# Two transformer layers on one core: experts on rows sorted through HBM, scores unsplit in row halves

## The chip, the cores and the metric

The kernel runs on one core of a Trainium2 chip. The metric is the device time of one execution in microseconds, lower is better. A core has five engines with instruction queues of their own: TensorE (PE, matmuls and transposes), VectorE (DVE), ScalarE (ACT), GpSimd (POOL) and SyncE (SP, which here only starts transfers). Each queue runs strictly in order; engines wait for each other through semaphores.

## What is computed

The input is 8 batches of 256 rows of 128 numbers. Four blocks follow one another, each as `x = layernorm(x + block(x))`:

1. attention with 16 query heads, 4 key/value heads of 64 and rotary positions, then the output projection Wo;
2. a 128 x 128 linear layer on rows and weights rounded to a 6-bit grid in blocks of 32;
3. attention inside segments of 64 rows (8 heads) plus attention among the segments' means (4 heads);
4. a router and 8 experts. The reference is

```python
logits = tokens @ Wr + br
probs = jax.nn.softmax(logits, axis=-1)
expert = jnp.argmax(probs, axis=-1)
max_prob = jnp.take_along_axis(probs, expert[:, None], axis=-1)
h = jax.nn.relu(jnp.einsum('td,edh->teh', tokens, W1) + b1[None])     # D=128, H=256, E=8
y = jnp.einsum('teh,ehd->ted', h, W2) + b2[None]
out = jnp.take_along_axis(y, expert[:, None, None], axis=1)[:, 0, :]
return (out * max_prob).reshape(x.shape)
```

Only one expert's result of a row is used.

## The kernel before

Each engine has an order written out as text (PE_ORDER, ACT_ORDER, DVE_ORDER, POOL_ORDER): a list of steps such as `S.6'`. The letter names the step, the number its part, and the ticks how many batches back it works: none is the newest batch, `'` the one before it, `''` the one before that. `sweep` runs such a list once a turn: three turns written out (batches 0, 1, 2), a loop for batches 3 to 7, and two last turns in which steps of missing batches fall out. So three batches are in work at a time, and one turn is one batch's worth of everything.

The attention steps. `X` transposes the rows, `K`, `Q` and `V` project them with split weights: a number is cut in a high and a low part (type fp32r), and three fp32r matmuls stand for one of full precision. `krt`, `qrt` on DVE and `krope`, `qrope` on POOL apply the rotary positions. ACT then writes the high part of the queries (`qhi`, into tile qs) and of the keys (`khi`), DVE the low part (`qlo`, L1185, and `klo`, L1171); high and low part of a head lie in the two halves of the 128 rows. `S.c` computes the scores of one head with four fp32r matmuls (L662 and L663: two row tiles of 128, each with khi and klo) into one half of the PSUM tile pS; it waits for the exponentials of the head two before. `max`, `exp`, `rsums` and `norm` (POOL) make the softmax, `Peven` and `Podd` transpose the probabilities through pP, `O` multiplies with V (L690, column halves), `f_Wo` is the output projection (L705).

Steps with `f_` are the rest of layer 0 (LayerNorm statistics, 6-bit rounding, its linear layer), steps with `t_` are layer 1. `t_route` finds the expert of each row and 1/sum of the exponentials, the gate. The experts are dense: for each of 8 experts `t_up.e` runs eight fp32r matmuls of 256 columns for all 256 rows (L829 to L832; rows of other experts get a bias of -2^100, so that the relu makes them zero), ACT writes the relu (`t_hid`, L1003), and `t_down.e` adds four fp32 matmuls to one sum in PSUM (L841). `t_moe` transposes that sum back, `t_stats.3` and `t_norm.3` are the last LayerNorm, and SP stores the batch.

`f_stats`, `t_stats` on POOL raise the variance to -1/2 between DVE's statistics and DVE's normalise step (L507, tile rstd).

Of the kernel before, what the change touches and what calls it, by code (L numbers as in the profile page):

```python
# [25 lines left out]
F32R = mybir.dt.float32r  # L26
ALU = mybir.AluOpType
# [23 lines left out]

C_COS = 0
# [8 lines left out]
C_COLS = C_PART + 2  # L61


def constants():
# [16 lines left out]
    c[:2 * E, C_PART + 1:C_PART + 2] = row >= E  # L81
    return c
# [5 lines left out]
    V.0' S.6' t_x2T.0'' Peven.1' Q.5' S.7' w.0' w.1' t_QK.0'' O.0' Podd.1' Q.6' S.8' Peven.2' t_V.0'' S.9'  # L88
    w.2' w.3' Q.7' Podd.2' t_SL.1'' O.1' X.0 Peven.3' S.10' S.11' w.4' w.5' t_SL.0'' Podd.3' O.2' t_Gp.0''
    S.12' Peven.4' O.3' t_SG.0'' S.13' w.6' w.7' Podd.4' t_PL.0'' K.0 S.14' Peven.5' t_OL.0'' S.15' w.8' w.9'  # L90
    Podd.5' t_oLT.0'' O.4' Peven.6' t_Y3.0'' O.5' Podd.6' K.1 Peven.7' O.6' t_x3T.0'' Podd.7' Q.0 t_LG.0''
    O.7' f_Wo.0' t_1hot.0'' f_Wo.1' t_up.0'' Q.1 t_up.1'' t_down.0'' t_up.2'' t_down.1'' t_up.3'' S.0
# [13 lines left out]
    rsums.2' t_means.0'' qrt.5' max.7' w.0' qlo.4' t_kL.0'' qrt.6' rsums.3' max.8' max.9' qlo.5' qrt.7'
    t_vL.0'' t_sL.1'' rsums.4' max.10' max.11' qlo.6' t_sL.0'' t_G.0'' max.12' rsums.5' t_sG.0'' xTlo.0 qlo.7'
    max.13' t_softG.0'' max.14' rsums.6' t_oL.0'' max.15' rsums.7' krt.0 w.5' t_stats.2'' w.6' t_norm.2''
    krt.1 w.7' t_x3lo.0'' w.8' t_route.0'' qrt.0 w.1' t_route.1'' klo.0 w.9' f_stats.0' f_norm.0' f_quant.0'
    qlo.0 f_quant.1' qrt.1 f_quant.2' max.0 max.1 qlo.1 qrt.2 rsums.0 max.2 max.3 qlo.2 qrt.3 f_stats.1' max.4  # L110
# [27 lines left out]

def two_layers(nc, const, x, Wq, Wkv, Wo, bo, wf, bf, wil, bil, wol, bol, wig, big, wog, bog,
               Wr, br, W1, b1, W2, b2, out):  # L140
# [11 lines left out]
    with ctx:  # L152
# [9 lines left out]
        far = cst[0:2 * E, C_FAR:C_FAR + E]  # L162
        is_hi, is_lo = cst[0:2 * E, C_PART:C_PART + 1], cst[0:2 * E, C_PART + 1:C_PART + 2]
# [69 lines left out]
        xa = [sb(f"xa{i}", [P, TT, D]) for i in range(2)]  # L233
# [39 lines left out]
        hot = sb("hot", [P, TT, E])  # L273
        hmax = sb("hmax", [P, TT])
# [4 lines left out]
        fin = sb("fin", [P, TT, D])  # L279

# [38 lines left out]
        khi_ready = sem("khi_ready")  # L319
        klo_ready = sem("klo_ready")  # L320
# [3 lines left out]
        qhi_ready = sem("qhi_ready")  # L324
        qlo_ready = sem("qlo_ready")
# [67 lines left out]
        gate_ready = sem("gate_ready")  # L393
        HTp_ready = sem("HTp_ready")
# [13 lines left out]
        def sweep(eng, order, step):  # L408
# [11 lines left out]
            with eng.Fori(3, B) as i:  # L420
                turn(i, i - 1, i - 2)
            turn(None, B - 1, B - 2)
            turn(None, None, B - 1)
# [26 lines left out]
        def _(sp):  # L450
# [30 lines left out]
            for b in range(B - 3, B):  # L481
                store(b)
# [861 lines left out]
```

## Time and profile before

| what | value |
| --- | --- |
| time, median of 3 runs | 624.6 us (624.07 to 625.3) |
| the profiled execution | 625.12 us, of it 623.2 us from the first to the last instruction |
| busy, share of the span | PE 537.5 us (86%), DVE 481.5 (77%), ACT 380.4 (61%), POOL 233.4 (37%) |
| mean granted TensorE clock | 0.963 of full speed |
| transfers | 8.37 MB in 12347 packets, nearly all in the first 30 us |

How to read the rows below. A line of the timeline holds the start in us, the duration in us, the engine, the line of the kernel, the operation, the tiles (output <- inputs), the shape and the number of instructions merged in it; a bracket gives the idle time before and who ended it. Matmuls overlap, so the spacing of starts is their cost and the duration includes a tail. A line of the groups by line holds the same, then after the bar the busy time in us and the mean duration in ns, and after the second bar the idle time ahead of them and what ended it. A line of the windows holds the stretch, its length, the busy time of PE, weight loads, DVE, ACT and POOL with the number of instructions, the granted clock, the share of the DMA engines and GB/s.

### The profile page before, as it was taken

To read this page: it belongs to the slowest core of one execution; us is meant where nothing else is said; L and a number is where in the kernel's file an instruction comes from. 1 tells how busy PE (TensorE), PEld (TensorE's weight loads), DVE (VectorE), ACT (ScalarE), POOL (GpSimd) and SP (SyncE) were. 2 spreads that over 40 slices of the span, in tenths; PEclk is the share of its full clock that TensorE was granted. 3 is DMA by queue.
4 is the path that set the end of the run, shared out by engine and by line. 5 is a ranking of instruction groups with operands and counts; after the bars stand their busy time and mean duration, and the time that the engine had idled before them with its cause. 6 is when DMAs were issued, how large, how long until landed. Compare 5 with 4: busy or idle time off the path is not lost.

```text
span 623.2 us, 13051 instructions
## 1 busy us (share of the span) xinstructions
PE 537.5 (86%) x3978; PEld 434.6 (70%) x3978; DVE 481.5 (77%) x1175; ACT 380.4 (61%) x1085; POOL 233.4 (37%) x220
## 2 busy tenths in 40 slices
PE   2677767999989998999999998999899999897576
PEld 1665555679768885778767885788677876685464
DVE  3696999969997799868996899769996899645311
ACT  3579436874777476955777377755786477721221
POOL 2354345443535145333544254424433353411000
PEclk9999959999999999999999999999999999998659
DMA  6500000000000000000000000000000000000000
GB/s 171 165 2 1 18 1 2 1 19 1 8 2 18 3 0 8 0 17 0 8 0 17 0 0 8 0 17 0 8 0 8 0 9 1 2 1 9 1 0 8
DMA packets 12347, 8.37 MB, mean 13 GB/s; under 512 B 1014, under 2 KB 11420, under 8 KB 12316
## 3 DMA queue, kind: packets, MB, share of 16 engines
q1 hardware_dynamic: 12316, 7.99, 4.5%
q8 instruction: 16, 0.26, 0.2%
q14 instruction: 15, 0.12, 0.1%
HBM read 6.94 MB, written 1.05 MB: 13 GB/s over the span
## 4 chain that ended last, share of the span: by engine, by line
PE 32%; DVE 29%; issue 27%; ACT 6%; POOL 4%; DVEq 1%; DMA 1%; SPq 0%; POOLq 0%; ACTq 0%
DVE qs L1185 6%; PE pO L690 5%; PE pP L676 5%; PE pS L662 4%; DVE qrt L1178 3%; DVE negmax L1194 3%; PE pS L663 3%; ACT khi L910 2%; PE pT L841 2%; ACT probs L929 2%; PE pT L745 2%; DVE xa L1140 1%; DVE klo L1171 1%; PE pT L776 1%; PE pQ L590 1%
## 5 line engine op out<-in xcount | busy, mean ns | idle before, releaser
L539 POOL TENSOR_TENSOR probs<-probs,rsums 128x1024 f32<-128x1024 f32 x64 | 121.3, 1895 | 77.6 <-DVE rsums L1201 77.4
L929 ACT ACTIVATE probs<-pS,negmax 128x256 f32<-128x256 f32 x256 | 119.6, 478 | 28.3 <-DVE negmax L1194 26.9
L1185 DVE TENSOR_TENSOR qs<-qrope,qs 64x256 fp32r<-64x256 f32 x128 | 95.5, 746 | 7.1 <-ACT qs L918 2.5
L662 PE MATMUL pS<-khi,qs 128*128 128x256 f32 x256 | 78.6, 329 | 21.3 <-DVE qs L1185 16.5
L534 POOL TENSOR_TENSOR qrope<-qrt 128x256 f32<-128x256 f32 x64 | 48.2, 754 | 126.4 <-DVE qrt L1178 126.3
L1194 DVE TENSOR_REDUCE negmax<-pS 128x2 f32<-128x512 f32 x128 | 85.2, 681 | 6.1 <-PE pS L663 3.9
L937 ACT ACTIVATE probsT<-pP 128x512 f32<-128x512 f32 x128 | 76.9, 601 | 16.1 <-PE pP L676 13.6
L1003 ACT ACTIVATE hid<-pT 128x512 f32<-128x512 f32 x64 | 38.3, 599 | 75.1 <-PE pT L832 75.1
L676 PE MATMUL pP<-cst,probs 128*128 128x128 f32 x512 | 79.1, 277 | 3.6 <-ACT probsT L937 2.7
L918 ACT ACTIVATE qs<-qrope 64x256 fp32r<-64x256 f32 x128 | 52.9, 413 | 35.3 <-POOL qrope L534 33.1
L662 PEld LDWEIGHTS pS<-khi,qs 128*128 128x128 f32 x256 | 50.7, 198 | 33.6 <-issue 26.4
L507 POOL TENSOR_TENSOR rstd<-var,epow 128x2 f32<-128x2 f32 x32 | 22.4, 699 | 136.2 <-DVE var L1124 136.2
L676 PEld LDWEIGHTS pP<-cst,probs 128*128 128x128 f32 x512 | 57.5, 141 | 22.2 <-issue 21.1
L690 PE MATMUL pO<-probsT,V 128*64 128x256 f32 x512 | 69.0, 390 | 1.5 <-ACT oT L943 1.2
L663 PE MATMUL pS<-klo,qs 128*128 128x256 f32 x256 | 69.0, 292 | 0.0
L841 PE MATMUL pT<-hid,w 128*128 128x256 f32 x256 | 66.4, 383 | 0.0
L590 PE MATMUL pQ<-xT_hi,wq_hi 128*128 128x256 f32 x128 | 42.4, 331 | 14.2 <-DVE qrt L1178 13.2
L929 ACT ACTIVATION_READ_ACCUMULATOR probs<-pS,negmax 128x1 f32 x256 | 53.1, 207 | 0.0
L663 PEld LDWEIGHTS pS<-klo,qs 128*128 128x128 f32 x256 | 51.2, 200 | 0.3
L1178 DVE TENSOR_TENSOR qrt<-pQ,cst 128x512 f32<-128x512 f32 x64 | 44.0, 688 | 5.1 <-PE pQ L592 2.1
L690 PEld LDWEIGHTS pO<-probsT,V 128*64 128x64 f32 x512 | 31.7, 136 | 23.0 <-issue 11.2
L841 PEld LDWEIGHTS pT<-hid,w 128*128 128x128 f32 x256 | 44.3, 191 | 4.0 <-ACT hid L1003 0.5
(201 smaller groups left out, 1184.4 us busy)
## 6 DMA issues: line engine op xcount, KB each, us to landing
x_in<-in_L_attn_x SPq DMA_DIRECT2D x8, 128.0 KB, 2.3
w<-in_L_ffn_W SPq DMA_DIRECT2D x1, 1024.0 KB
x_res<-in_L_attn_x SPq DMA_DIRECT2D x8, 128.0 KB, 2.0
out<-fin SPq DMA_DIRECT2D x8, 128.0 KB, 1.8
wq<-in_L_attn_Wq SPq DMA_DIRECT2D x1, 512.0 KB, 4.5
wo<-in_L_attn_Wo SPq DMA_DIRECT2D x1, 512.0 KB
wkv<-in_L_attn_Wkv SPq DMA_DIRECT2D x1, 256.0 KB, 3.3
cst<-in_constants SPq DMA_DIRECT2D x1, 256.0 KB, 3.5
```

Of the source, the lines that this page charges most:

```text
L539: g.tensor_tensor(probs[:, c % 2], probs[:, c % 2], rsums[:, c % 2, :].unsqueeze(2).to_broadcast([P, 2 * TT, N]), ALU.mult).then_inc(probs ...
L662: mm(o, q, khi[:, kv, :], start=True, stop=False)
L663: last = mm(o, q, klo[:, kv, :], start=False, stop=True)
L676: last = tr(pP[:, kt * N + t * P:kt * N + (t + 1) * P], probs[:, c % 2, h * TT + t, kt * P:(kt + 1) * P], ident)
L690: last = mm(pO[h * DH:(h + 1) * DH, 0:N], V[:, kt, kv * DH:(kv + 1) * DH], probsT[:, c % 2, h, kt * N:(kt + 1) * N], start=(kt == 0), stop ...
L841: last = mm(o, w2[:, c, j, :], hid[:, c % 2, j, :], start=False, stop=(c == E - 1 and j == HC - 1))
L918: s.activation(qs[h * DH:(h + 1) * DH, c % 2, h, :], qrope[h * DH:(h + 1) * DH, c % 2, :], ACT.Copy).then_inc(qhi_ready, 1)
L929: s.activation(probs[:, pair % 2, k, :], pS[:, h, t * N:(t + 1) * N], ACT.Exp, bias=negmax[:, pair % 2, k:k + 1], accum_out=psums[:, pair ...
L937: s.activation(probsT[:, c % 2, h, :], pP[:], ACT.Copy).then_inc((pTeven_ready, pTodd_ready)[h], 1)
L1178: v.tensor_tensor(qrt[:, c % 2, :], pQ[:].rearrange("p a c -> p (a c)"), cossin, ALU.mult).then_inc(qrt_ready, 1)
L1185: v.tensor_tensor(qs[(1 - h) * DH:(2 - h) * DH, c % 2, h, :], qrope[h * DH:(h + 1) * DH, c % 2, :], qs[h * DH:(h + 1) * DH, c % 2, h, :], ...
L1194: v.tensor_reduce(negmax[:, pair % 2, h * TT:(h + 1) * TT], pS[:, h, :].rearrange("p (t k) -> p t k", k=N), AX.X, ALU.max, negate=True).th ...
```

## The change

**Experts of seven batches.** Batches 0 to 6 lose t_1hot, t_up, t_hid, t_down, t_moe, t_stats.3 and t_norm.3 from the turns; only batch 7 keeps them. Instead each of these batches counts, with four small matmuls (`t_pos`), how many rows of the same expert stand before each row, and DVE turns that into a row number in an HBM buffer with a region for each expert (`t_slot`; `base` keeps how far each region is filled). POOL sends the 256 rows there (`t_scatter`, two indirect transfers a batch): 128 numbers, the gate, and the row's place in the output. Ahead of that ACT fills the whole buffer (8 x 1920 rows of 528 bytes) with rows that point nowhere (`empty`, at the end of turn 1).

**The tail.** The turn lists are replaced at the end by four written tails (PE_TAIL, ACT_TAIL, DVE_TAIL, POOL_TAIL), which hold what is left of batches 6 and 7 and, between the steps of batch 7, the sorted rows. DVE makes a table of 22 blocks of 128 rows, each of one expert (`z_table`, twelve small steps); SP reads the block numbers and loads the blocks; TensorE reads each block's expert number into a register and addresses the weights with it. A pair of blocks goes through `z_T` (transposes), `z_hi` and `z_lo` (split), `z_up` (eight fp32r matmuls, rows stationary, weights moving), `z_relu`, `z_hT` and `z_hTs` (transposes of the hidden rows), `z_down`, `z_stats`, `z_rstd`, `z_norm` and `z_out`, two indirect transfers on POOL to the rows' places in the output.

**Scores.** The split of queries and keys goes away. ACT copies the rotated keys in full fp32 (`kd`), each key head in both halves of the rows; `S.c` now does a pair of heads: four fp32 matmuls of 64 rows, head 0 on the upper and head 1 on the lower half, straight from qrope. qhi, qlo, klo fall away. S waits for both exponentials of the pair before.

**Orders.** All four lists are new. f_xdT and f_F move to the next turn; POOL's turns are written out instead of looped.

The diff, cut to its core:

```diff
+SORTED = B - 1
+SLOTS = SORTED * N // P
+REGION = (SLOTS + 1) * P
+ROW = D + 4
+
+ZBLK = SLOTS + E - 1
+ZPAIRS = (ZBLK + 1) // 2
+ZALL = 2 * ZPAIRS
...
+    Q.5' w.0' Peven.1' O.0' S.3' Podd.1' w.1' f_xdT.0'' Q.6' w.2' f_F.0'' Peven.2' Q.7' S.4' Podd.2' O.1' X.0 w.3'
+    w.4' t_x2T.0'' Peven.3' S.5' Podd.3' t_QK.0'' w.5' w.6' K.0 Peven.4' O.2' t_V.0'' S.6' Podd.4' O.3' w.7'
+    t_SL.1'' t_SL.0'' O.4' Peven.5' t_Gp.0'' S.7' t_SG.0'' Podd.5' w.8' w.9' t_PL.0'' O.5' t_OL.0'' Peven.6' K.1
+    t_oLT.0'' Podd.6' t_Y3.0'' Peven.7' Q.0 O.6' Q.1 t_x3T.0'' Podd.7' S.0 O.7' t_LG.0'' V.0 Q.2 f_Wo.0' f_Wo.1' S.1
+    Q.3 t_pos.0'' Peven.0 Q.4 S.2 Podd.0
+"""
+PE_TAIL = """
...
+    O.6' t_pos.0'' O.7' f_Wo.0' f_Wo.1' z_T.0' f_xdT.0' f_F.0' z_T.1' z_up.0' z_T.2' t_x2T.0' t_QK.0' z_up.1' t_V.0'
+    t_SL.1' t_SL.0' z_T.3' t_Gp.0' t_SG.0' z_hT.0' t_PL.0' z_up.2' t_OL.0' z_hT.1' t_oLT.0' z_T.4' z_down.0' z_T.5'
+    t_Y3.0' z_up.3' z_hT.2' z_down.1' z_down.2' z_hT.3' t_x3T.0' z_up.4' z_T.6' t_LG.0' z_up.5' t_1hot.0' z_hT.4'
+    z_T.7' z_down.3' z_up.6' z_hT.5' z_T.8' t_up.0' z_down.4' z_T.9' z_up.7' z_hT.6' t_up.1' t_down.0' z_down.5'
...
+            sp.wait_ge(PTp_ready, B * HEADS)
+            sp.wait_ge(Sp_ready, B * PAIRS)
+            sp.wait_ge(table, TABLE)
+            sp.wait_ge(scattered, SORTED * TT * 16)
+            for j in range(ZALL):
+                row = sp.value_load(zrow[0:1, j:j + 1], min_val=0, max_val=(E * REGION) // P - 1)
+                sp.dma_start(xblk[j], rows_by_expert[bass.ds(row * P, P), :]).then_inc(xblk_ready[j // 2], 16)
...
+                if kind == "t_scatter":
...
+                    at = xrow[:, :, D + 1:D + 2].bitcast(I32)
+                    g.tensor_scalar(at, at, N, None, ALU.add).then_inc(place_ready, 1)
...
+                    for t in range(TT):
+                        g.indirect_dma_start(rows_by_expert, bass.IndirectOffsetOnAxis(slot[:, t:t + 1], 0), xrow[:, t, :],
+                                             None).then_inc(scattered, 16)
...
+                if kind == "z_out":
+                    pool.wait_ge(zfin_ready, 2 * c + 2)
+                    for j in (2 * c, 2 * c + 1):
+                        g.indirect_dma_start(out.rearrange("b n d -> (b n) d"),
...
                 if kind == "S":
 
-                    kv, pair, h = c // GROUP, c // 2, c % 2
+                    kv = 2 * c // GROUP
...
+                    if c or not first(b):
+
+                        pe.wait_ge(exp_ready, n(b, TT * HEADS, 2 * TT * c))
+                    pe.wait_ge(qrope_ready, n(b, PAIRS, c + 1))
                     for t in range(TT):
-                        q, o = qs[:, pair % 2, h, t * P:(t + 1) * P], pS[:, h, t * N:(t + 1) * N]
-                        mm(o, q, khi[:, kv, :], start=True, stop=False)
-                        last = mm(o, q, klo[:, kv, :], start=False, stop=True)
+                        for h in range(2):
+                            rows = slice(h * DH, (h + 1) * DH)
+                            last = mm(pS[:, h, t * N:(t + 1) * N], qrope[rows, c % 2, t * P:(t + 1) * P], kd[rows, kv, :],
+                                      start=True, stop=True)
                     last.then_inc(Sp_ready, 1)
...
+                if kind == "z_up":
...
+                    for q in range(2):
+                        e = zexpert[2 * c + q] = pe.value_load(ztab[0:1, 2 * c + q:2 * c + q + 1], min_val=0, max_val=E - 1)
+                        of = lambda w: w[:, bass.ds(e, 1), :].rearrange("p a n -> p (a n)")
+                        at, o = slice(q * P, (q + 1) * P), pS[:, c % 2, q * HID:(q + 1) * HID]
+                        mm(o, first_rows[:], of(b1_rows), start=True, stop=False)
+                        mm(o, z_hi[:, c % 2, at], of(w1_hi), start=False, stop=False)
+                        mm(o, z_lo[:, c % 2, at], of(w1_hi), start=False, stop=False)
+                        last = mm(o, z_hi[:, c % 2, at], of(w1_lo), start=False, stop=True)
+                    last.then_inc(zHp_ready, 1)
...
+                if kind == "empty" and first(b):
+                    act.wait_ge(rows_zeroed, 10)
+                    for e in range(E):
+                        s.dma_start(rows_by_expert[e * REGION:(e + 1) * REGION, :].rearrange("(a p) r -> p a r", p=P),
+                                    empty[:].unsqueeze(1).to_broadcast([P, REGION // P, ROW])).then_inc(emptied, 16)
```

## Rows read from the trace of the kernel before

**Rows 1.** The page, part 1: busy us, share of the span, instructions.

```profile
PE 537.5 (86%) x3978; PEld 434.6 (70%) x3978; DVE 481.5 (77%) x1175; ACT 380.4 (61%) x1085; POOL 233.4 (37%) x220
```

**Rows 2.** Windows: one looped turn, then three stretches after batch 7's f_Wo.

```profile
306.80:375.20 68.40, 64.12 (x500) 52.28 (x496) 58.50 (x143) 46.43 (x134) 28.48 (x27) 1.00 0.02 6
...
545.80:568.00 22.20, 20.32 (x139) 17.91 (x139) 9.03 (x36) 5.81 (x11) 3.37 (x5) 1.00 0.00 1
568.00:597.60 29.60, 17.55 (x99) 11.23 (x99) 14.75 (x53) 5.54 (x13) 2.08 (x3) 0.60 0.02 5
597.60:623.20 25.60, 18.91 (x99) 15.89 (x99) 2.33 (x12) 5.16 (x9) 0.69 (x1) 0.83 0.02 5
```

**Rows 3.** Timeline, PE: f_Wo of the first and of the last of 8 batches.

```profile
70.67 3.81 PE L705 MATMUL pF<-wo,oT 128*128 128x128 f32 x32 [0.57 <-ACT oT L943]
...
545.76 2.05 PE L705 MATMUL pF<-wo,oT 128*128 128x128 f32 x16 [0.47 <-ACT oT L943]
```

**Rows 4.** Timeline, PE, one looped turn: pO, a head's S, t_up, t_down.

```profile
306.09 1.08 PE L690 MATMUL pO<-probsT,V 128*64 128x256 f32 x8
307.10 0.66 PE L676 MATMUL pP<-cst,probs 128*128 128x128 f32 x4
...
317.50 0.36 PE L662 MATMUL pS<-khi,qs 128*128 128x256 f32 x1
...
318.06 0.28 PE L662 MATMUL pS<-khi,qs 128*128 128x256 f32 x1
...
344.78 0.37 PE L829 MATMUL pT<-onehotT,others 128*128 128x256 f32 x1
...
345.81 0.28 PE L590 MATMUL pQ<-xT_hi,wq_hi 128*128 128x256 f32 x1
...
347.82 1.02 PE L841 MATMUL pT<-hid,w 128*128 128x256 f32 x4
348.56 0.41 PE L829 MATMUL pT<-onehotT,others 128*128 128x256 f32 x1
```

**Rows 5.** Groups by line and shape, DVE, 306.8 to 375.2 us.

```profile
L1185 DVE TENSOR_TENSOR qs<-qrope,qs 64x256 fp32r<-64x256 f32 x16 | 12.1, 756 | 1.0 <-ACT qs L918 0.3 <-DVE rscale L1029 0.2
L1194 DVE TENSOR_REDUCE negmax<-pS 128x2 f32<-128x512 f32 x16 | 10.6, 681 | 0.4 <-DVE zr L1045 0.2
...
L1171 DVE TENSOR_TENSOR klo<-krope,khi 64x512 fp32r<-64x512 f32 x4 | 2.7, 686 | 1.3 <-ACT khi L910 1.2
```

**Rows 6.** Groups by line and shape, ACT, 306.8 to 375.2 us.

```profile
L929 ACT ACTIVATE probs<-pS,negmax 128x256 f32<-128x256 f32 x33 | 15.4, 478 | 4.1 <-DVE negmax L1194 3.9
L918 ACT ACTIVATE qs<-qrope 64x256 fp32r<-64x256 f32 x16 | 6.6, 413 | 2.4 <-POOL qrope L534 2.1
L1003 ACT ACTIVATE hid<-pT 128x512 f32<-128x512 f32 x8 | 4.8, 599 | 8.4 <-PE pT L832 8.4
```

**Rows 7.** Timeline, SP: the two large weight loads and the next transfer.

```profile
13.20 1.49 SPq L455 DMA_DIRECT2D w<-in_L_ffn_W  x2
14.73 7.19 SPq L455 DMA_DIRECT2D b2s<-in_L_ffn_b  x1
```

**Rows 8.** Windows: five microseconds of the loads.

```profile
20.00:25.00 5.00, 1.96 (x9) 1.99 (x10) 4.57 (x8) 0.52 (x3) 0.73 (x1) 1.00 1.06 326
```

**Rows 9.** Timeline, DVE: start and end of the last LayerNorm.

```profile
617.79 0.61 DVE L1217 SCALAR_TENSOR_TENSOR y<-pT,gate,xa 128x128 f32<-128x128 f32 x2 [20.97 <-PE pT L847]
...
620.37 0.60 DVE L1140 TENSOR_SCALAR fin<-y,mean,rstd 128x128 f32<-128x128 f32 x2 [0.79 <-POOL rstd L507]
```

**Rows 10.** Tile fin: a batch's store from issue to landing.

```profile
DMA to landing us min/median/max: 1.8/1.8/1.9
```

**Rows 11.** Timelines of DVE and POOL: means in a turn and in the tail.

```profile
374.12 1.66 DVE L1237 TENSOR_SCALAR means<-segsum 128x16 f32<-128x16 f32 x1
...
373.86 1.89 POOL L539 TENSOR_TENSOR probs<-probs,rsums 128x1024 f32<-128x1024 f32 x1 [0.25 <-DVE rsums L1201]
...
571.28 0.17 DVE L1237 TENSOR_SCALAR means<-segsum 128x16 f32<-128x16 f32 x1
```

More of the change, by code:

```diff
@@ L82, in constants @@
     return c
 PE_ORDER = """
[L88 to L92, printed above, removed]
@@ L104 @@
 """
 DVE_ORDER = """
[L106 to L110, printed above, removed]
@@ L273, in two_layers @@
         hot = sb("hot", [P, TT, E])
+        chosen = sb("chosen", [P, 1 + TT, E], F32R)
+        before_r = sb("before_r", [P, P], F32R)
+        ones_r = sb("ones_r", [P, P], F32R)
+        xrow = sb("xrow", [P, TT, ROW])
+        empty = sb("empty", [P, ROW])
+        spot = sb("spot", [P, TT, E])
+        where = sb("where", [P, TT, E])
+        row_no = sb("row_no", [P, TT])
+        slot = sb("slot", [P, TT], I32)
         hmax = sb("hmax", [P, TT])
@@ L402, in two_layers, with rounds, sweep @@
         RSTEPS = 8
+        TABLE = 12
         stored = sem("stored")
+        def rounds(b, k, per):
+            return n(b, 2 * per, per * (k % 2)) if k < 2 else B * per if k == 3 else n(b, per, 0)
         def pairs(t):
             return t.rearrange("p (a c) -> p a c", c=D)
-        def sweep(eng, order, step):
+        def sweep(eng, order, tail, step, loop=True):
             def turn(newest, one_back, two_back):
@@ L419, in sweep @@
             turn(2, 1, 0)
[L420 to L423, printed above, removed]
+            if loop:
+                with eng.Fori(3, B) as i:
+                    turn(i, i - 1, i - 2)
+            else:
+                for i in range(3, B):
+                    turn(i, i - 1, i - 2)
+            for kind, c, back in steps(tail):
+                b = B - back
+                step(b, kind, c)
         block = ctx.enter_context(nc.Block())
@@ new lines, in step @@
+                if kind == "z_hT":
+                    pe.wait_ge(zh_ready, c + 1)
+                    if c == 0:
+                        pe.wait_ge(pTodd_ready, B * PAIRS)
+                    else:
+                        pe.wait_ge(zhT_ready, c)
+                    for k in range(2 * HC):
+                        last = tr(pP[:, k * P:(k + 1) * P], hz[:, c % 2, k * P:(k + 1) * P], ident)
+                    last.then_inc(zhTp_ready, 1)
+                if kind == "z_down":
+                    if c == 0:
+                        pe.wait_ge(oT_ready, B * PAIRS)
+                    if c == 1:
+                        pe.wait_ge(y_ready[0], 2 * B)
+                    if c >= 2:
+                        pe.wait_ge(zy_ready, 2 * (c - 1))
+                    pe.wait_ge(zhT_ready, c + 1)
+                    for q in range(2):
+                        e, o = zexpert[2 * c + q], (pO, pF)[c % 2][:, q * D:(q + 1) * D]
+                        mm(o, first_rows[:], b2_all[:, bass.ds(e, 1), :].rearrange("p a n -> p (a n)"), start=True, stop=False)
+                        for k in range(HC):
+                            last = mm(o, hzT[:, c % 2, (q * HC + k) * P:(q * HC + k + 1) * P],
+                                      w2[:, bass.ds(e, 1), k, :].rearrange("p a n -> p (a n)"), start=False, stop=(k == HC - 1))
+                    last.then_inc(zYp_ready, 1)
@@ L1323 @@
+                if kind == "z_norm":
+                    dve.wait_ge(zmean_ready, c + 1)
+                    dve.wait_ge(zrstd_ready, c + 1)
+                    for q in range(2):
+                        v.tensor_scalar(xblk[2 * c + q][:, 0:D], zy[:, c % 2, q, :], zmean[:, q:q + 1], zrstd[:, q:q + 1],
+                                        ALU.subtract, ALU.mult).then_inc(zfin_ready, 1)
+            sweep(dve, DVE_ORDER, DVE_TAIL, step)
 _INS = ['L0_attn_x', 'L0_attn_Wq', 'L0_attn_Wkv', 'L0_attn_Wo', 'L0_attn_bo', 'L0_ffn_weight', 'L0_ffn_bias',
```

500 lines of the change are left out of this document (376 added, 124 removed).

## The prediction

> **What bounds the kernel now.** First the page's busy shares [rows 1]: TensorE 86%, VectorE (DVE) 77%, ScalarE (ACT) 61%, GpSimd (POOL) 37%. Shares hide stages, so next the windows by stage [rows 2]. From 170 to 512 us five turns repeat at 68.4 us, and in one of them TensorE is busy 64.1 us, DVE 58.5, ACT 46.4, POOL 28.5: TensorE sets the pace, DVE stands close behind, and 4.3 us are left as waits. After the last attention the picture turns: from 568 us DVE, ACT and POOL are mostly idle, and the time is the latency of one batch's chain and its experts, with TensorE granted 0.60 and 0.83 of its clock, so partly the lower level of 1.2 GHz. Third, I mark each batch at the start of its output projection f_Wo: 70.7 us for batch 0, 545.8 for batch 7, 77.4 us before the end [rows 3]. The forecast is built on these marks.
>
> **TensorE in a turn.** Removed: the dense experts of one batch. The 8 matmuls of one t_up start at 344.78 and the next step at 345.81, 1.03 us; the four of t_down at 347.82 and the next step at 348.56, 0.74, with its waits up to 0.85 [rows 4]. Eight of each, 8.3 + 6.5, and 0.6 for the one-hot and the last transposes: 15.4 us. The scores: one head goes from 317.50 to 318.06, 0.56 us, and 16 heads 9.0 us [rows 4]. After, a pair of heads takes four fp32 matmuls of 64 rows. No row shows row halves. In full fp32 four matmuls of 256 columns span 1.02 us with a tail of 0.38, so 0.215 each; the eight column-half matmuls of pO are followed by the next step after 1.01 us, 0.126 each, so there two halves do run side by side [rows 4]. Bounds for a pair, with 0.1 of start: 0.6 side by side, 0.96 one after another. I take 0.6, by the row of the other kind of halves: 8 x 0.6 = 4.8 us, 7.7 at the other end. New is t_pos, four small matmuls, 0.5. Sum: 64.1 - 15.4 - 9.0 + 4.8 + 0.5 = 45.0 us.
>
> Does the change of shape cost something by itself? The eight column-half matmuls last to 307.17, and the full-array step after them starts at 307.10 [rows 4]: no emptying shows there. The Trainium skill says the opposite on its page "TensorEngine Tiling (Array Packing)", section "Key Properties": changing the tiling mode drains TensorE. The trace doesn't show it for column halves, and no row shows it for row halves; what it would make of the time is priced as rival B.
>
> **DVE, ACT and POOL in a turn.** DVE loses 16 qlo (12.1 us), 4 klo (2.7), x3_lo (0.4) and one LayerNorm of four (from y to the statistics 1.8 by [rows 9], two fin longer here at 1.0, some 3.1 with contention); it gains chosen, spot and five small ones of t_slot at about 0.17, 1.1 us: 58.5 - 18.3 + 1.1 = 41.3 [rows 2, 5]. ACT loses 16 qhi (6.6), 8 hid (4.8) and three copies (1.2): 33.8 [rows 2, 6]. POOL loses one rstd, gains an integer add, 0.7 each, and two indirect transfers: 28.5 and these. So TensorE at 45.0 still leads, DVE follows at 41.3, and with the 4.3 us of waits a turn takes 49. Ends: 46 (waits nearly gone), 52 (scores at 7.7). S now needs all of pS free, both heads' exponentials done: 0.6 + 2 x 0.68 + 2 x 0.96 = 3.9 us for a pair (two exponentials of 0.478 for a head) [rows 5, 6], 31 of 49 us for eight, so it stays covered; without that cover each pair's excess would be DVE's wait at max.
>
> **The one-time costs.** ACT issues eight transfers that empty the HBM rows: 15360 rows of 528 B, 8.1 MB. At the 326 GB/s of the loads [rows 8] that is 25 us. Rows show that a full queue holds its engine: SP stood 7.19 us on b2s, 4 KB, behind the two 1 MB weight loads, which need 6.4 us at that rate [rows 7, 8]. So ACT comes free when about six of eight have drained, some 20 us. Queued behind on ACT are exp.0 and exp.1 of the next batch, and behind these S, max and norm of the whole pipeline. Meanwhile DVE has about 9 us of LayerNorms and quantising to do (545.8 to 568 in [rows 2]), and ACT has 15 us of slack in the turn after. I book a loss of 10 us; ends 0 and 25. POOL's t_scatter.0 waits for the emptied rows too, but stands a turn later. The 32 small bias copies on SP and POOL's two memsets run beside the loop: SP only fetches there, POOL is idle 20 us a turn; uncovered they would cost under 0.5 us each.
>
> **The marks after.** Batch 0: 70.7 - 12.1 - 2.7, and 2 us back for the single score buffer: 58. Six periods of 49, and 46 for the last, where no newer batch's X, K and first Q run: 340. With the 10 us batch 7's f_Wo starts at 408 us.
>
> **The tail.** Eleven pairs of blocks. TensorE per pair: two transposes 0.3, z_up 1.03, four transposes 0.55, z_down 0.65 (six matmuls of 128 columns at about half of 0.215, estimated): 2.5, 28 us in all. DVE per pair: what the last LayerNorm shows from 617.79 to 0.79 before 620.37, 1.8, its normalise 0.6 [rows 9], and z_lo, 256 columns where max takes 0.68 for 512, about 0.45: 2.9, 32 us. ACT 0.4 + 0.6 + 0.6, 18 us. From f_Wo to the end DVE is now busy 26 of 77.4 us and TensorE 56.8, of which 15.4 are batch 6's experts and go [rows 2]. By sum all fits. By order it doesn't: behind t_x3T.0' stand seven z_up, eight z_down, seven z_hT and five z_T, 17.8 us, in the one stretch where TensorE sets the pace, the last batch's experts. What earlier blocks delay in the chain is set against the experts that no longer interrupt it. So 77.4 + 17.8 = 95 us.
>
> Unknown here: 22 register loads on TensorE's queue (and 22 on SP). Nothing shows one; below it is nothing, above a whole transfer's landing of 1.8 us [rows 10], which for the 14 in that last stretch is 25 us. As one word moves and not 128 KB, I take about 0.2 us each, within the rounding. An indirect transfer on POOL lies between SP's 0.75 a piece and the held 7.19 [rows 7]; I take 1 us, near the first. Then 14 in the turns and 22 in the tail are covered by POOL's idle time, but for the two ahead of its last rstd.
>
> **Sum.** 408 + 95 = 503 us of span. The profiled execution took 625.12 for a span of 623.2, so 1.9 more, and stands 0.5 over the median of 624.6: 504 us. Likeliest, chance 0.5, own range 484 to 526.
>
> **Rivals.**
> A, more of the gain arrives: ACT isn't held, and a turn takes 45.5. For it: the orders are rewritten for the new loads. Against: SP's 7.19 us, and 4.3 us of waits where one engine led; now two are near. 58 + 6 x 45.5 + 43 + 90 + 1.4 = 465. Chance 0.2.
> B, row halves run one after another (2.9 us a turn), or TensorE empties at each change of shape (one matmul's 0.28 us twice for eight pairs, 4.5): 3.5 us for seven turns, 529. For it: no row with row halves; against: the column halves. Chance 0.15.
> C, the tail is a queue of register loads and POOL issues: 30 us more, 534. For it: a load stands ahead of each block and the queue is in order. Against: few words. Chance 0.12.
> D, the other side: each indirect issue holds POOL. In the tail 22 run in about 55 us, so the time passes 624.6 when 22 X - 55 exceeds 120, from X = 8 us. SP's 7.19 would give 607. For it: DVE and POOL do hold each other up; means took 1.66 us, to 375.78, while POOL's probs ran to 375.75, and 0.17 with POOL idle [rows 11]. Chance 0.02.
> The Trainium skill, page "SBUF — State Buffer", in its box on the "DVE blocks DMA" trap, gives the reverse as a rule: two-port operations of DVE keep GpSimd from writing a transfer's descriptors. The trace agrees that the two exclude each other; no run here shows a transfer starved by it.
> That the change does less than it says: 22 blocks are moved and computed whatever the counts; that is in the sum.
>
> About 0.2% (1.2 us) is what a measurement can tell from no change. All cases but D lie far below: faster 0.97, same 0.01, slower 0.02. The range 468 to 545 holds the likeliest, B and C; it cuts most of A, D and the far ends.
>
> **What would show it.** Marks of f_Wo 49 us apart and the first at 58; a score pair at 0.6 or 0.96; ACT without work for some 20 us after the first f_Wo; POOL's indirect issues near 1 us; gaps ahead of each z_up; 95 us after the last f_Wo. What makes it wrong most of all is the period: 1 us of it is 7 us of the time.

## The result, and the profile after

The changed kernel takes 587.8 us (median of 4 runs, 583.8 to 588.3) against 625.0 for the kernel before beside it: 0.9385 of its time, 95% interval 0.9336 to 0.9435. It is faster, as forecast, but by 6% where 504 us would have been 19%, and outside the range. The profiled execution took 587.34 us for a span of 585.0, 82 us over the 503 of the sum.

The marks of f_Wo show where the 82 us lie. Timeline of the changed kernel, PE, batches 0, 1, 4, 5 and 7 (start, length, line):

```profile
70.72 3.73 PE L910 MATMUL pF<-wo,oT 128*128 128x128 f32 x32
...
153.53 3.73 PE L910 MATMUL pF<-wo,oT 128*128 128x128 f32 x32
...
322.88 3.73 PE L910 MATMUL pF<-wo,oT 128*128 128x128 f32 x32
...
378.42 3.73 PE L910 MATMUL pF<-wo,oT 128*128 128x128 f32 x32
...
491.54 4.54 PE L910 MATMUL pF<-wo,oT 128*128 128x128 f32 x32 [0.48 <-ACT oT L1204]
```

The first mark stands where it stood before [rows 3], not at 58: +12.7. From batch 0 to 1 it takes 82.8, not 59 (49 and the booked 10): +23.8. The next five periods last 55.5 to 57.1, together 282.0 where 5 x 49 = 245 were forecast: +37.0; the last 56.0, not 46: +10.0. The tail is 93.5, not 95: -1.5. Sum 82.0.

Windows of the changed kernel: one turn, cut where t_x2T starts, the second part of the next turn, and the tail (length, then busy us and instructions of PE, PEld, DVE, ACT, POOL, then the granted clock, the share of the DMA engines and GB/s):

```profile
322.88:347.76 24.88, 19.76 (x149) 14.86 (x147) 21.04 (x59) 12.65 (x44) 15.15 (x16) 1.00 0.00 0
347.76:378.42 30.66, 29.85 (x254) 21.84 (x255) 21.20 (x57) 21.69 (x64) 14.52 (x13) 1.00 0.04 13
...
403.30:435.51 32.21, 31.41 (x253) 22.91 (x254) 21.26 (x57) 21.79 (x64) 14.51 (x13) 0.95 0.04 9
...
491.54:585.00 93.46, 69.97 (x500) 59.18 (x500) 55.02 (x237) 26.05 (x56) 37.38 (x44) 0.90 0.11 30
```

The same cut of a turn in the kernel before:

```profile
340.97:370.52 29.55, 28.84 (x206) 26.25 (x207) 25.06 (x66) 17.63 (x48) 10.17 (x11) 1.00 0.00 0
370.52:409.36 38.84, 35.26 (x294) 26.06 (x292) 33.43 (x79) 28.80 (x87) 18.28 (x15) 1.00 0.03 10
```

Before, TensorE fills the first stretch (28.8 of 29.6 us). The change takes 9.1 us of TensorE's work out of it, but it gets only 4.7 us shorter: now the chain from f_Wo over two LayerNorms and the quantising, with VectorE busy 21.0 of 24.9 us, sets it. The second stretch is TensorE's (29.85 of 30.66; in every second turn 31.41 of 32.21, at a lower granted clock). The window over a whole turn [rows 2] couldn't show that.

A pair's scores, timeline, PE:

```profile
331.22 1.13 PE L867 MATMUL pS<-kd,qrope 64*128 64x256 f32 x8
332.28 0.66 PE L881 MATMUL pP<-cst,probs 128*128 128x128 f32 x4
```

The next step starts 1.06 us later, where 0.6 was forecast, so eight pairs cost 8.5 us a turn and not 4.8. The code issues four matmuls, the record counts eight: each fp32 matmul is two records. So the eight records of pO [rows 4] were four matmuls as well, and the four of t_down were two (the code of the kernel before issues two an expert, not four). A whole fp32 matmul of 256 columns therefore costs 0.43 us and not 0.215, a column half of pO 0.25 and not 0.126.

The hold on ACT, timelines of ACT and DVE:

```profile
69.27 25.16 ACTq L1259 DMA_DIRECT2D rows_by_expert<-empty  x8
94.53 0.47 ACT L1190 ACTIVATE probs<-pS,negmax 128x256 f32<-128x256 f32 x1 [25.29 <-issue]
```

```profile
96.50 0.18 DVE L1472 RECIPROCAL rsums<-psums 128x4 f32<-128x4 f32 x1 [24.72 <-ACT probs L1190]
...
100.09 0.40 DVE L1398 TENSOR_TENSOR y<-pF,xb 128x256 f32<-128x256 f32 x1
```

ACT issues for 25 us and does nothing else. VectorE stops too: in its order the reciprocal of pair 0, which waits for ACT, stands ahead of f_stats.0. From 74 to 94 us next to nothing runs, and TensorE comes back at the lower of its two clock levels (granted 0.50):

```profile
74.00:94.00 20.00, 0.46 (x5) 0.26 (x3) 0.00 (x0) 0.00 (x0) 0.00 (x0) 0.57 1.22 275
94.00:104.00 10.00, 5.05 (x20) 3.76 (x21) 7.36 (x22) 4.10 (x16) 3.73 (x4) 0.50 0.70 159
```

### The profile page after: what moved, and what is told of

The parts are those of the page before. It is cut to its first block, busy times and chain, and to the rows that moved or that the text cites. A ratio compares the mean times of both kernels' runs of the same rounds, so it can differ in the third digit from the quotient of the medians.

```text
span 585.0 us, 11886 instructions
## 1 busy us (share of the span) xinstructions
PE 474.0 (81%) x3563; PEld 353.7 (60%) x3563; DVE 390.8 (67%) x1123; ACT 303.7 (52%) x913; POOL 273.8 (47%) x276
## 3 DMA queue, kind: packets, MB, share of 16 engines
q10 hardware_dynamic: 15488, 8.11, 6.0%
q0 software_dynamic: 1152, 1.87, 1.0%
## 4 chain that ended last, share of the span: by engine, by line
issue 28%; DVE 24%; PE 21%; POOL 14%; ACT 5%; ACTq 4%; DMA 1%; DVEq 1%; SPq 0%; POOLq 0%
POOL probs L710 5%; PE pS L867 5%; DVE negmax L1465 5%; ACTq L1259 4%; ACT probs L1190 3%; PE pF L910 3%; PE pP L881 3%; DVE qrt L1457 3%; POOL out L748 2%; PE pO L895 2%; DVE xa L1430 2%; POOL xb L685 2%; POOL krope L699 1%; POOL rstd L678 1%; POOL zrstd L744 1%
## 5 line engine op out<-in xcount | busy, mean ns | idle before, releaser
L1190 ACT ACTIVATE probs<-pS,negmax 128x256 f32<-128x256 f32 x256 | 117.4, 471 | 79.0 <-DVE negmax L1465 53.5
L867 PE MATMUL pS<-kd,qrope 64*128 64x256 f32 x512 | 78.5, 428 | 25.9 <-ACT probs L1190 25.6
L1465 DVE TENSOR_REDUCE negmax<-pS 128x2 f32<-128x512 f32 x128 | 82.7, 683 | 19.3 <-PE pS L867 19.1
L867 PEld LDWEIGHTS pS<-kd,qrope 64*128 64x128 f32 x512 | 46.9, 197 | 42.6 <-ACT probs L1190 29.9
L895 PEld LDWEIGHTS pO<-probsT,V 128*64 128x64 f32 x512 | 33.5, 141 | 24.9 <-issue 11.5
L1472 DVE RECIPROCAL rsums<-psums 128x4 f32<-128x4 f32 x64 | 11.2, 175 | 55.7 <-ACT probs L1190 53.5
L678 POOL TENSOR_TENSOR rstd<-var,epow 128x2 f32<-128x2 f32 x25 | 17.6, 706 | 62.4 <-DVE var L1412 62.4
L796 PEld LDWEIGHTS pQ<-xT_hi,wq_hi 128*128 128x128 f32 x128 | 25.2, 197 | 24.6 <-DVE qrt L1457 21.5
L797 PE MATMUL pQ<-xT_lo,wq_hi 128*128 128x256 f32 x128 | 37.1, 290 | 0.0
L798 PE MATMUL pQ<-xT_hi,wq_lo 128*128 128x256 f32 x128 | 36.9, 288 | 0.0
L1204 ACT ACTIVATE oT<-pO 128x256 f32<-128x256 f32 x64 | 24.7, 385 | 18.7 <-PE pO L895 18.7
L910 PE MATMUL pF<-wo,oT 128*128 128x128 f32 x256 | 30.7, 279 | 0.5 <-ACT oT L1204 0.5
L910 PEld LDWEIGHTS pF<-wo,oT 128*128 128x128 f32 x256 | 30.0, 196 | 1.3 <-ACT oT L1204 1.3
```

The costliest lines, as they stand in the source:

```text
L796: mm(o, a_hi, b_hi, start=True, stop=False)
L797: mm(o, a_hi, b_lo, start=False, stop=False)
L867: last = mm(pS[:, h, t * N:(t + 1) * N], qrope[rows, c % 2, t * P:(t + 1) * P], kd[rows, kv, :], start=True, stop=True)
L895: last = mm(pO[h * DH:(h + 1) * DH, 0:N], V[:, kt, kv * DH:(kv + 1) * DH], probsT[:, c % 2, h, kt * N:(kt + 1) * N], start=(kt == 0), stop ...
L910: last = mm(pF[:, c * D:(c + 1) * D], oT[:, p, c * P:(c + 1) * P], wo[:, p, :], start=(p == 0), stop=(p == PAIRS - 1))
L1190: s.activation(probs[:, pair % 2, k, :], pS[:, h, t * N:(t + 1) * N], ACT.Exp, bias=negmax[:, pair % 2, k:k + 1], accum_out=psums[:, pair ...
```

## The experiments

The theory was formed from these views: the hold is a pure stall, and a turn is two stretches with different leaders. The rivals are TensorE's sum over the whole turn, which the forecast used, and the chain of the single score buffer. All ratios are to the kernel before, with 95% intervals.

**Emptying on SP.**

```diff
 ACT:  -  if kind == "empty" and first(b): ... 8 x s.dma_start(rows_by_expert[...], empty)
 SP:      fetch(1, 0)
       +  sp.wait_ge(rows_zeroed, 10)
       +  for e in range(E): sp.dma_start(rows_by_expert[...], empty).then_inc(emptied, 16)
          fetch_residual(1, 0)
```

> The eight transfers that empty the HBM rows are issued by SP behind the fetch of batch 1, no longer by ACT. Theory (the hold is a pure stall: ACT stands 25 us, DVE behind the reciprocal of pair 0, TensorE and POOL behind DVE): the second mark of f_Wo comes 57 us after the first instead of 82.8, the other periods stay at 56, total 562 (558 to 566). Rival (the pipeline has slack that made up for most of the hold, or 8 MB of writes disturb the loads and the first batch): 12 us or less come back, 576 or more.

560.8 us, ratio 0.898 (0.893 to 0.903). Second mark 58.4 us after the first (24.4 less than in the changed kernel), the next five periods 55.6 to 57.1. The stall was pure: 27 us come back in all. SP now stands 26 us at the issuing, but nothing shows a wait for it. The 8.1 MB beside the first batch disturb nothing that shows (first mark 67.7).

**The same transfers on ACT in larger pieces.**

```diff
-  empty = sb("empty", [P, ROW])                    # each row of 528 B a piece
+  empty = sb("empty", [P, REGION // P, ROW])       # 15 rows of a partition a piece
...
-  rows_by_expert[...].rearrange("(a p) r -> p a r", p=P), empty[:].unsqueeze(1).to_broadcast(...)
+  rows_by_expert[...].rearrange("(p a) r -> p a r", p=P), empty[:]
```

> The eight transfers stay on ACT, at the same place and of the same 990 KB, but each partition writes its 15 rows as one piece of 7920 B from a wider tile, not 15 pieces of 528 B. If the hold comes from the pieces (an issue writes a descriptor for each), ACT comes free within 8 us of the first issue, total 563 (558 to 570). If it comes from the bytes, as the forecast had it (the full queue drains at the rate of the writes), ACT stands 18 us or more, total 580 or more.

567.9 us, ratio 0.910 (0.907 to 0.913); second mark after 64.8. Timeline, ACT:

```profile
69.01 8.54 ACTq L1259 DMA_DIRECT2D rows_by_expert<-empty  x8
77.65 0.47 ACT L1190 ACTIVATE probs<-pS,negmax 128x256 f32<-128x256 f32 x1 [8.68 <-issue]
```

The same bytes hold ACT 8.5 us, though at some 410 GB/s they still need about 20 us to land. So the hold goes with the number of pieces (15488 packets in ACT's queue, now 1152), not with the bytes. What makes ACT stand is not separated: that the pieces are written out, or that the queue is full of them. The single issues (shortest, median and longest in ns; the changed kernel, then this run):

```profile
L1259 ACTq DMA_DIRECT2D rows_by_expert<-empty x8: 439/3452/3614, 69.3 to 90.8; - x8
```

```profile
L1259 ACTq DMA_DIRECT2D rows_by_expert<-empty x8: 392/1268/1427, 69.0 to 76.3; - x8
```

In small pieces the first issue takes 0.44 us and each later one 3.4 to 3.6, about what 990 KB take at the 275 GB/s of the window above (3.7): that looks like a wait for the transfer ahead. In large pieces a later issue takes about 1.3 us where the data need 2.5. The Trainium skill, page "Perfetto Trace Analysis", section "What 'DMA-bound' means", says of a sequencer's track that is solid with transfers that descriptors are being made there, not data moved, and that large descriptors help. The two runs agree that larger pieces help; in large pieces the track also ends long before the data do (8.5 against about 20 us), while in small pieces both last about as long, so that no run here tells the two apart.

**Scores from rounded operands.**

```diff
-  kd = sb("kd", [P, KVH, N]);  qrope = sb("qrope", [P, 2, N])
+  kd = sb("kd", [P, KVH, N], F32R);  qrope = sb("qrope", [P, 2, N], F32R)
...                                   # the blocks of sorted rows get a tile of their own instead of kd's
```

> Scores from operands rounded to the one-pass fp32r type (q and k are rounded; so the scores are approximate), the same row halves and orders. A pair falls from 1.07 us to 0.4 to 0.55. Theory of two stretches (VectorE paces the 24 us behind f_Wo, TensorE the 31 us after): only the four pairs of the second stretch count, 4 x 0.6 = 2.4 us a turn, total 570 (565 to 575). Rival 1 (TensorE's sum paces the whole turn): 8 x 0.6 = 4.8 us a turn, total 554. Rival 2 (the chain S, max, exp on the single score buffer paces): the turn keeps its 56, 5 us come back in the first batch, total 583.

586.5 us, ratio 0.935 (0.930 to 0.939): no gain over the changed kernel. Windows of one turn:

```profile
321.99:347.15 25.16, 19.81 (x133) 15.09 (x131) 21.20 (x59) 12.45 (x44) 15.15 (x16) 0.86 0.00 0
347.15:378.68 31.53, 29.09 (x238) 21.42 (x239) 21.29 (x57) 21.96 (x64) 14.52 (x13) 0.95 0.04 13
```

A pair does take 0.43 us. Timeline, PE:

```profile
325.65 0.50 PE L867 MATMUL pS<-kd,qrope 64*128 64x256 f32 x4
326.08 0.39 PE L796 MATMUL pQ<-xT_hi,wq_hi 128*128 128x256 f32 x1
```

But TensorE is granted less of its clock: 0.86 to 0.93 in the first stretch of every steady turn, where the changed kernel has 1.00, and 0.95 or less in the second of every turn, where the changed kernel has that in every second turn. The miss of the theory's 570 left open whether TensorE sets the second stretch at all.

**Scores one head after the other.**

```diff
-  for t in range(TT):
-      for h in range(2): ... mm(...)          # one wait, one semaphore for the pair
+  for h in range(2):
+      pe.wait_ge(exp_ready, n(b, TT * HEADS, 2 * TT * c - TT * (1 - h)))
+      for t in range(TT): ... mm(...)
+      last.then_inc((S0p_ready, Sp_ready)[h], 1)     # max waits for its head
```

> S works one head after the other; each head waits for its own exponentials alone and tells max by its own semaphore, as before the change. The halves then no longer run side by side, if they did: a pair takes 1.7 us or more. Theory of two stretches: four pairs of the second stretch cost 0.65 us more each, the turn goes to 58 or 59, the first mark comes up to 4 us earlier, total 595 (588 to 606). Rival 2 (the single score buffer paces): the wait per head takes more off than the price adds, first mark 6 to 8 us earlier and turns 1 to 3 us shorter, total 570. Were the halves never side by side, the pair stays at 1.07.

588.1 us, ratio 0.940 (0.935 to 0.946), the same as the change. A pair still takes 1.07 us, so the order of the halves doesn't matter, and nothing shows them side by side. The wait per head brings little, if anything: the first score comes at 20.57 us and the first mark at 68.2, 47.6 later (49.1 in the changed kernel, and 47.9 to 51.3 in the other runs with the same steps in the first batch). Both expectations were off: neither did a pair cost more, nor does the single score buffer pace.

**The slot early.**

```diff
 PE:  -  ... f_Wo.0' f_Wo.1' S.1 Q.3 t_pos.0'' Peven.0 ...
      +  ... f_Wo.0' t_pos.0'' f_Wo.1' S.1 Q.3 Peven.0 ...
 DVE: -  ... qrt.2 f_stats.0' ... f_stats.1' rsums.3 t_slot.0''
      +  ... qrt.2 t_slot.0'' f_stats.0' ... f_stats.1' rsums.3
```

> t_pos stands between the two halves of f_Wo and t_slot ahead of f_stats.0, where VectorE is idle for 1.8 us; nothing else moves. Theory of two stretches: the 2.6 us of t_slot leave the stretch that VectorE paces, a turn goes from 56 to 54, total 574 (570 to 580). Rival 1 (TensorE's sum paces): nothing is taken from TensorE, so no change, 588 within 2.

574.9 us, ratio 0.918 (0.915 to 0.920), as expected. The turns last 53.8 to 54.4. The first stretch falls to 23.5 us with the same work on TensorE:

```profile
317.13:340.60 23.47, 19.74 (x148) 14.91 (x147) 20.42 (x59) 12.67 (x44) 13.97 (x14) 1.00 0.00 0
340.60:371.30 30.70, 29.86 (x254) 21.90 (x255) 21.24 (x57) 21.67 (x64) 15.78 (x14) 1.00 0.04 13
```

That is 1.4 us a turn. The other 0.8 (on average) is the clock: every second turn of the changed kernel, those of 57.1 us, starts its second stretch at a granted 0.68 (290.66 to 296.00 us), behind TensorE's wait of 1.27 us for t_x2T, and here, with a wait of 0.4, none does. The turns between have the same 1.27 us and keep 1.00, so the wait alone doesn't decide it. The step itself costs less as well: in the changed kernel its cast ends as POOL's normalising does (343.49 + 1.89 us); here no normalising runs beside the cast, though one runs beside an earlier operation of the step, which takes 0.91 us for it. Timelines, DVE, of the changed kernel and of this run:

```profile
343.70 1.71 DVE L1613 CAST slot<-row_no 128x2 int32<-128x2 f32 x1
```

```profile
320.95 0.17 DVE L1613 CAST slot<-row_no 128x2 int32<-128x2 f32 x1
```

**Both together, and V moved.** The first run has the emptying on SP and the early slot; in the second V.0 also goes from ahead of f_Wo to behind Q.3.

> Both mended steps together: the emptying issued by SP and t_slot with t_pos at f_Wo. Theory (the hold and the slot lie on different stretches and add): 588 - 27 - 13 = 548 (544 to 553), seven periods near 54 to 55. Rival (with the hold gone another chain is next and the slot's gain is swallowed): 555 or more.

547.0 us, ratio 0.877 (0.874 to 0.879): the two add.

> As the run with both, and V.0 (0.8 us of TensorE) moves from ahead of f_Wo to behind Q.3, out of the stretch that TensorE fills (29.9 of 30.7 us) into the one where it has 3.8 us to spare. Theory of two stretches: 0.7 us a turn, 4 to 6 us less than the run with both. Rival (the waits of the second stretch, not TensorE's sum, set its length): no change within 2 us.

547.2 us, ratio 0.876 (0.874 to 0.878): no change. From t_x2T to f_Wo 29.8 us instead of 30.7, as TensorE's sum has it, but f_Wo to t_x2T 24.0 to 24.1 instead of 23.5: most of the work moved came back in the other stretch, although TensorE has idle time there. Windows of one turn:

```profile
343.55:367.58 24.03, 20.44 (x154) 15.61 (x152) 21.38 (x63) 13.51 (x47) 13.96 (x14) 1.00 0.00 0
367.58:397.38 29.80, 29.00 (x247) 21.11 (x248) 20.49 (x52) 20.78 (x60) 15.81 (x14) 1.00 0.04 10
```

A steady turn is 0.3 us shorter (53.9); in the profiled execution the last period takes that back (56.4 us instead of 53.5, its second stretch at a granted 0.91 instead of 1.00).

**The one-time memsets.** POOL's two memsets (step brows) move from behind qrope.0 to ahead of norm.6. In the run with both steps they stood here:

```profile
116.40 0.73 POOL L709 TENSOR_TENSOR qrope<-qrt 128x256 f32<-128x256 f32 x1
117.07 1.81 POOL L727 MEMSET w<- 128x2048 f32 x1
118.81 0.97 POOL L728 MEMSET wq<- 128x1024 f32 x1
120.60 0.72 POOL L709 TENSOR_TENSOR qrope<-qrt 128x256 f32<-128x256 f32 x1 [0.82 <-DVE qrt L1456]
```

> As the run with the emptying on SP and the early slot, and POOL's two one-time memsets (1.81 and 0.97 us, in that run between qrope.0 and qrope.1 of batch 2) move into POOL's idle 7.4 us ahead of norm.6. Theory (the memsets hold the queries of the next pair, and all behind them): the stretch from 91.5 to 126.6 loses its extra 4 us, total 543 to 544. Rival (covered, as the forecast booked it, under 0.5 us each): 546 or more.

545.3 us, ratio 0.872 (0.870 to 0.873), the fastest version (the run with Podd.1 below is its equal). The second mark comes 54.1 us after the first instead of 58.4, so the memsets did cost 4.3, some 1.6 of it as a lower granted clock behind them. The second stretch of that turn, before and after the move:

```profile
91.97:126.59 34.62, 31.48 (x254) 22.76 (x254) 23.29 (x57) 21.95 (x66) 16.36 (x14) 0.95 0.03 9
```

```profile
94.66:125.28 30.62, 29.91 (x254) 21.98 (x255) 20.84 (x57) 21.96 (x66) 16.35 (x14) 1.00 0.03 10
```

The medians differ by 1.7 only and the time is a microsecond over the one expected; in these two traces the first mark is 3 us later and the last period 0.9 longer. Why is not shown.

**The same TensorE work in either stretch.**

```diff
-  for kt in range(TT):
+  for kt in list(range(TT)) * (3 if (kind, c) == ("Podd", 1) else 1):     # the other run: ("Podd", 5)
```

> The run with SP's emptying, the early slot and the moved memsets, and the four transposes of Podd.1 are done three times over (0.44 us each time, so 0.88 us more of TensorE in every turn; the result is the same). Podd.1 stands in the first stretch, ahead of a wait of 0.8 us. Theory of two stretches (VectorE paces there): a turn stays within 0.3 us of 54.1, total 545 to 547. Rival (TensorE's sum paces the whole turn): 0.9 us a turn, 551 to 552.

> The same 0.88 us of TensorE at Podd.5, in the second stretch, where TensorE is busy 29.9 of 30.7 us. Theory of two stretches and TensorE's sum alike: 0.8 to 0.9 us a turn, total 550 to 552. Rival (a chain of waits sets the second stretch, as the moved V.0 and the f32r scores could be read): 0.4 us a turn or less, 546 to 548.

With Podd.1 544.8 us, ratio 0.870 (0.868 to 0.872); with Podd.5 549.1, ratio 0.878 (0.876 to 0.879), a microsecond under the time expected, with turns as expected. Windows of one turn of each:

```profile
288.00:342.11 54.11, 50.39 (x410) 37.66 (x409) 41.65 (x116) 34.06 (x107) 29.76 (x28) 1.00 0.02 7
```

```profile
289.66:344.66 55.00, 50.46 (x410) 37.68 (x409) 41.70 (x116) 34.28 (x107) 29.75 (x28) 1.00 0.02 7
```

The same 0.8 us more of TensorE (49.6 without it) costs nothing in the first stretch and all of it in the second. So TensorE's sum does not pace the whole turn: it sets the second stretch, and in the first there is room. The room is that of this place, ahead of a wait of 0.8 us; V.0, put behind Q.3, did cost 0.6 in the same stretch.

**The f32r scores again, without the wait.**

> As the run with the emptying on SP and the early slot, with scores from rounded (fp32r) operands, 0.43 us a pair instead of 1.07; scores are approximate. Theory (TensorE's sum sets the second stretch, and alone the f32r run lost its gain to the granted clock, 0.69 behind TensorE's wait for t_x2T): without that wait the clock stays up, a turn goes from 54.2 to 52, total 533 (529 to 538). Rival (other waits of the second stretch take over, or the clock falls for want of work on TensorE): 543 or more.

549.6 us, ratio 0.879 (0.878 to 0.881): no gain over 547.0. The clock is granted at 0.86 in the first stretch and 0.95 in the second of the turn from 232 to 287 us, which takes 55.1. But the clock is not all of it. In the turn from 342 to 396 us the second stretch is granted 1.00, TensorE is busy 2.1 us less than in the run without rounded scores, and the stretch lasts as long (this run, then the run with both steps):

```profile
365.72:396.38 30.66, 27.77 (x238) 20.18 (x239) 21.18 (x57) 21.76 (x64) 15.78 (x14) 1.00 0.04 9
```

```profile
366.37:397.04 30.67, 29.85 (x253) 21.89 (x254) 21.26 (x57) 21.64 (x64) 15.80 (x14) 1.00 0.04 9
```

What the lighter scores give there stands as waits of TensorE, 0.9 us in all for ACT's copies of the transposed probabilities, 0.6 for its copy of the attention output, 0.5 for VectorE's vG. So another chain through the other engines is about as long as TensorE's work in this stretch; which one was not tried.

**VectorE work put back into the first batch.**

```diff
+  if first(b):
+      for k in range(2 - h):          # behind each max
+          v.tensor_reduce(spare[:, at:at + 2], cossin..., AX.X, ALU.max)
```

> The changed kernel with 24 spare reductions on VectorE behind the 16 max of batch 0 alone (about 0.6 us each, 14.6 us in all: as much as qlo and klo took there); nothing reads them. If VectorE paced the first batch, as the term 70.7 - 12.1 - 2.7 has it, the first mark comes 12 us or more later (83). If TensorE and the chain of a pair (S, max, exp) pace it, the work fits into VectorE's idle half and the mark moves by 5 us or less. All later marks keep their distances.

One run, 599.2 us. The 24 reductions take 15.5 us, the first mark comes at 80.5, 9.8 later: between the two expectations. Most steps from one pair's scores to the next went from 4.2 to about 6 us (26.14, 32.62, 38.79, 44.80): what was put behind max lies in the chain of a pair, and TensorE's clock fell to 0.66 and 0.83 from 30 to 50 us. In the changed kernel TensorE is busy 19.1 of the 20 us from 30 to 50, VectorE 12.8. A reading that fits, but that nothing separates from the fall of the clock: the two limits lie close together there, so that taking VectorE's work away met TensorE, and putting it into the chain made the chain the longer.

**One register load for all blocks.** TensorE reads the first block's expert number and uses it for all 22, so 21 of its 22 loads and the other experts' weights are left out; SP's 22 loads stay.

> TensorE loads the expert's number once and uses it for all 22 blocks (so 21 of 22 register loads are left out, and the other experts' weights are not used; the work is the same). If a load costs some 0.5 us of TensorE's queue and stands on the path (15 gaps of 7.3 us in all ahead of z_up), the tail from the last f_Wo falls from 93.5 to 86 to 89. If the gaps are covered, as the forecast had it, it falls by under 2 us.

One run, 587.0 us; tail 584.7 - 492.5 = 92.2 us instead of 93.5, and other runs with all loads have tails of 92.2 to 93.5 (96.1 once). The gaps were covered.

## Why the prediction failed, step by step

**The periods (+47 us, and 9 us of the first one).** The step that failed is "so TensorE at 45.0 still leads, DVE follows at 41.3, and with the 4.3 us of waits a turn takes 49", in two ways.

First, "I take 0.6, by the row of the other kind of halves": the eight records of pO were counted as eight matmuls. Counted as four, that row gives 1.01 for a pair; the row was the right one, its reading was not. With 1.06 a pair and 8.5 us, S alone adds 3.7 us, most of what TensorE's 49.6 stands over 45.0. Even the upper bound of 0.96 lay below the truth, as it took the 0.215 of a record for a matmul. Of rival B, halves one after another fits: their order didn't matter, and in f32r a half matmul of 256 columns takes 0.11 us, as a full one does (0.12). Its price of 2.9 us a turn measured 3.7. Four whole fp32 matmuls would take 1.7 us, so a half of 64 rows is cheaper than a whole one, though nothing shows it beside another; why is open. B's second mechanism doesn't show: the step behind the four f32r halves starts 0.43 us after the first of them, so no emptying of TensorE at a change of shape fits in. The Trainium skill names such a draining on its page "TensorEngine Tiling (Array Packing)", section "Key Properties"; no run here shows a cost of it.

Second, and this decides, the sum over the turn was taken for its length. In the forecast's own terms the mean turn of 56.4 stands 7.4 over the 49: 4.6 more of TensorE, 1.6 more of waits, 0.8 to 0.9 of clock on average, and 0.3 of rounding (45.0 + 4.3). But the price of the scores is not what keeps the turn from 49: with rounded scores at 0.43 us a pair, less than the 0.6 forecast, turns still take 53.4 to 55.1, and the one with the lines above, with the full clock in its second stretch, 54.1. VectorE's sum was right (41.3, measured 42.2), ACT's too (33.8, 34.3); but different engines lead in the two stretches, and the work that left TensorE in the first uncovered VectorE's chain there: moving t_slot off that chain shortens it by 1.4 us with TensorE's work the same. The added transposes show both sides: 0 us a turn in the one, 0.85 in the other. In the second stretch TensorE leads only just, as the rounded scores show.

**The emptying (+24).** Of the 23.8 us, 14.4 are the hold, booked at 10 and 24.4 by the run with the emptying on SP; the other 9.4 are the turn, with the memsets in it: 58.4 without the hold where 49 was forecast. "ACT comes free when about six of eight have drained, some 20 us" had the size nearly right (25). That the bytes set it is wrong, as the larger pieces show (8.5). A queue full of pieces is not ruled out: at 275 GB/s some 6.9 of 8.1 MB had moved when ACT came free. What failed is the credit set against the hold: "DVE has about 9 us of LayerNorms" and "15 us of slack in the turn after". In the orders the work stood behind the very exponentials that waited, and the slack gave back nothing. The memsets booked at "under 0.5 us each" cost 4.3 together once the hold was gone, with the clock; beside the hold their share isn't separated.

**The first mark (+12.7).** "70.7 - 12.1 - 2.7 + 2" took VectorE's work off as if it alone paced the first batch. TensorE is full there for most of the scores (19.1 of the 20 us from 30 to 50), and the scores themselves got no lighter (8.5 us, 9.0 before). That the buffer's wait per head brings little is shown; which limit holds after the last score (54.9 to 70.7 us) was only read from the order (f_Wo stands behind S.0 of the next batch, which waits for kd) and not tried.

**What held.** The time of the tail, 95 forecast and 93.5 measured, but in part by luck. Windows before, cut at t_x3T of batch 7, and after:

```profile
545.76:592.76 47.00, 35.62 (x231) 27.86 (x231) 21.83 (x78) 10.11 (x20) 5.45 (x8) 0.80 0.01 4
592.76:623.20 30.44, 21.19 (x107) 17.22 (x107) 4.32 (x22) 6.41 (x13) 0.69 (x1) 0.78 0.01 4
```

```profile
491.54:534.43 42.89, 29.88 (x219) 24.37 (x220) 25.85 (x90) 9.70 (x22) 7.67 (x11) 0.82 0.16 39
534.43:585.00 50.57, 40.10 (x283) 34.81 (x281) 29.18 (x148) 16.35 (x34) 29.71 (x33) 0.97 0.07 22
```

From t_x3T on the tail is 20.1 us longer, where 17.8 was forecast; ahead of it 4.1 us shorter, where no change was. TensorE's 56.8 - 15.4 + 28 = 69.4 measured 70.0 because two misses cancel: counted from start to start, the blocks took some 38 us and not 28 (a z_down of a pair 1.12 us and not 0.65, its ten records read as six; a z_up with its two register loads 1.58 and not 1.03), and batch 7's own steps some 32 and not 41.4, at a higher granted clock. VectorE 58, measured 55. An indirect issue takes 0.95 to 1.2 us on POOL, 1 was taken, so rival D has no ground. Rival C falls with the tail's length and with the run of one register load. Rival A was the wrong way.

## What to carry to other kernels

Before work is taken off the leading engine, cut the turn where the chain forces a wait and ask in each stretch who is next: a sum over a whole turn hides two leaders. Adding a harmless 0.9 us of an engine's work at two places is a sharper test of who leads where than removing work: after a removal a second chain just as long may hold the time, and here the granted clock changed too. Ahead of a price taken from a row, count the records of a known step against the matmuls that the code issues. An engine that issues large transfers in many small pieces can be held by them for as long as they take; give them to an idle queue, or make the pieces large.

## What the runs showed of the hardware unexpectedly

An fp32 matmul stands as two records. With 64 rows and 256 columns a record takes 0.13 us (1.06 for eight), with 128 rows 0.22 (0.44 from one matmul of t_QK to the next); in f32r it is 0.11 and 0.12. So half the rows are cheaper in full fp32 only. Eight transfers of 990 KB moved at 275 GB/s in pieces of 528 B and at 410 in pieces of 7920 B. With rounded scores TensorE's granted clock was 0.86 to 0.93 in the first stretch of steady turns that without them have 1.00 at about the same length, its wait for t_x2T grew from 0.4 to 1.1 us (emptying on SP and slot early in both), and three of five turns took 54.9 to 55.1 us where they take 53.8 to 54.2 without.
